# Two-layer decoder on one core: the input in halves, ScalarE's weight sums, a 16-bit key/value bias, and the first stages' side work placed anew

## What was changed

- The input arrives in two transfers of four tiles, and VectorE's first statistics, the first norms and the second half's statistics are interleaved by halves. The transfers are ordered anew: the key/value bias ahead of the context, the second projection's weights and `ctx_sb` behind the feed-forward weights.
- TensorE waits for half of the constants, runs 16 matmuls whose results nobody reads, and 10 more after the second projection.
- The key/value bias row is in all 128 partitions of `bkvr`. Partitions from 64 on have their own upper 16 bits (`bkv_hi`, read in place with a stride) taken off, and those from 96 on once more, so that partitions 0, 64 and 96 hold three 16-bit parts of it; `first3` has ones in these three rows. One bf16 matmul with `first3` stands for the two float32 ones.
- All eight key/value tiles come before the second projection, in two PSUM banks by turns.
- The sums of the weights' magnitudes are ScalarE's, as activations with an accumulated output, between its first copies of key/value tiles; the clamps are GpSimd's; VectorE does the four score products that it had shared with GpSimd, and sums each query's scores behind its products.
- GpSimd zeroes the four pads after the first norm's factors; VectorE's constants for the sixth step come after the second norm. Some semaphores are merged.

```diff
         bkvr = sb("bkvr", [P, 2 * D])
+        first3 = sb("first3", [P, P], BF16)
+        third = sb("third", [P, 1])
...
         VI = sb("VI", [P, NT, D], F16)
+        bkv_hi = bkvr[:, :].bitcast(BF16).rearrange("p (c a) -> p c a", a=2)[:, :, 1]
...
         SUB_READY, P_READY = 10, 13
+        W_SCRATCH = [A[:, 8192 + 2048 * i:10240 + 2048 * i] for i in range(2)]
...
         def _(sp):
-            sp.dma_start(X[:, :, :], x_in.rearrange("b (j p) d -> p (b j) d", p=P)).then_inc(S["x_loaded"], 16)
+            x_tiles = x_in.rearrange("b (j p) d -> p (b j) d", p=P)
+            sp.dma_start(X[:, 0:4, :], x_tiles[:, 0:4, :]).then_inc(S["x_loaded"], 16)
+            sp.dma_start(X[:, 4:NT, :], x_tiles[:, 4:NT, :]).then_inc(S["x2_loaded"], 16)
             sp.dma_start(wqkvT[:, :, :], wqkvT_in.rearrange("(k p) c -> p k c", p=P)).then_inc(S["w0_loaded"], 16)
-            sp.dma_start(wprojT[:, :, :], wprojT_in.rearrange("(k p) c -> p k c", p=P)).then_inc(S["w0_loaded"], 16)
+            sp.dma_start(bkvr[:, :], row(bkv_in)).then_inc(S["bkv_loaded"], 16)
...
             sp.dma_start(wkv5[:, :, :], wkv_in.rearrange("(k p) c -> p k c", p=P)).then_inc(S["ctx_loaded"], 16)
-            sp.dma_start(bkvr[:, :], row(bkv_in)).then_inc(S["ctx_loaded"], 16)
-            sp.dma_start(ctx_sb[:, :, :], ctx_in.rearrange("b (j p) d -> p (b j) d", p=P)).then_inc(S["ctx_loaded"], 16)
...
             sp.dma_start(w2stage, w2T_in.rearrange("(k p) c -> p k c", p=P)).then_inc(S["w2_loaded"], 16)
+            sp.dma_start(wprojT[:, :, :], wprojT_in.rearrange("(k p) c -> p k c", p=P)).then_inc(S["wp_loaded"], 16)
+            sp.dma_start(ctx_sb[:, :, :], ctx_in.rearrange("b (j p) d -> p (b j) d", p=P)).then_inc(S["wp_loaded"], 16)
...
             norm_rstd(0)
+            for pad in (wupq[:, :, :, :], wupk[:, :, :, :], wuv[:, :], woT4[:, :, :]):
+                g.memset(pad, 0.0).then_inc(S["pads_ready"], 1)
...
             g.memset(kpart[:, :, :, 3, :].rearrange("p t h d -> p (t h) d"), 0.0).then_inc(S["pads_ready"], 1)
-            score_products(pool, g, 1, S["prod1_ready"], range(2, 3))
-            score_products(pool, g, 0, S["prod1_ready"], range(3, 4), range(2, 4))
-            score_products(pool, g, 1, S["prod1_ready"], range(3, 4))
+            score_products(pool, g, 1, S["prod1_ready"], range(2, 4))
...
             value_products(pool, g, 1, S["prod1_ready"])
-            done = 22
+            done = 20
...
                     done += 1
+            pool.wait_ge(S["wabs_ready"], 2)
...
             norm_rstd(1, 1, 2)
+            for w, (stage, dst) in enumerate(((w1stage, w1t), (w2stage, w2t))):
+                pool.wait_ge(S["wq_step"], w + 3)
+                g.tensor_scalar(dst[:, :, :], stage, 1.0, -1.0, ALU.min, ALU.max).then_inc(S["w_ternary"], 1)
...
             w_flat = [w1stage.rearrange("p k c -> p (k c)"), w2stage.rearrange("p k c -> p (k c)")]
-            for t in range(NT - 2):
+
+            def weight_size(w):
+
+                act.wait_ge(S[("w1_loaded", "w2_loaded")[w]], 16)
+                a.activation(W_SCRATCH[w], w_flat[w], ACT.Abs, accum_out=wsum[:, w:w + 1]).then_inc(S["wabs_ready"], 1)
+
+            weight_size(0)
+            copy_kv(0)
+            weight_size(1)
+            for t in range(1, NT):
                 copy_kv(t)
-                if t == 3:
-                    copy_T(1, 0, 0)
-                if t in (3, 4):
-                    act.wait_ge(S["wscale_ready"], 2)
-                    a.activation(w_flat[t - 3], w_flat[t - 3], ACT.Identity, scale=wrec[:, t - 3:t - 2], bias=roundc[:, 0:1]).then_inc(S["wq_step"], 1)
...
-
-            for s in range(1, NT):
+                if t in (4, 5):
+                    act.wait_ge(S["front_step"], 6)
+                    a.activation(w_flat[t - 4], w_flat[t - 4], ACT.Identity, scale=wrec[:, t - 4:t - 3], bias=roundc[:, 0:1]).then_inc(S["wq_step"], 1)
+            for s in range(NT):
...
                                  accum_out=sum2[:, i % 2, e:e + 1]).then_inc(S["exp2_ready"], 1)
-            a.activation(VABS[:, 0:NT - 2, :], KV[:, 0:NT - 2, D:2 * D], ACT.Abs).then_inc(S["vabs_ready"], 1)
-            for t in range(NT - 2, NT):
-                copy_kv(t)
-            act.wait_ge(S["kv_copied"], NT)
-            a.activation(VABS[:, NT - 2:NT, :], KV[:, NT - 2:NT, D:2 * D], ACT.Abs).then_inc(S["vabs_ready"], 1)
+            a.activation(VABS[:, :, :], KV[:, :, D:2 * D], ACT.Abs).then_inc(S["vabs_ready"], 1)
...
             T = nc.tensor
-            pe.wait_ge(S["const_ready"], 18)
+            pe.wait_ge(S["const_ready"], 9)
...
+            keep_warm(7, 16)
+            pe.wait_ge(S["const_ready"], 18)
...
                     if s == 1:
-                        pe.wait_ge(S["w0_loaded"], 32)
+                        pe.wait_ge(S["w0_loaded"], 16)
                     project(0, s - 1, s - 1, 2 + (s - 1) % 2, wqkvT, 384, S["qkv_psum"], S["qkv_ready"], s - 2)
-            pe.wait_ge(S["ctx_loaded"], 64)
+            pe.wait_ge(S["ctx_loaded"], 32)
+            pe.wait_ge(S["front_step"], 4)
...
-                if 2 <= t < NT - 2:
+                if t >= 2:
...
                     T.matmul(ps[:, kv_bank(t), :], ctxT[:, k, t * P:(t + 1) * P], wkv5[:, k, :], start=(k == 0), stop=False)
-                T.matmul(ps[:, kv_bank(t), :], onesf[0:1, :], bkvr[0:1, :], start=False, stop=True).then_inc(S["kv_psum"], 1)
-
-            for t in range(NT - 2):
+                T.matmul(ps[:, kv_bank(t), :], first3[:, :], bkv_hi, start=False, stop=True).then_inc(S["kv_psum"], 1)
+
+            for t in range(NT):
...
                 project_kv(t)
-                if t == 3:
-                    to_T(1, 0, AT[:, 0, :], S["prod0_ready"], 9)
-            pe.wait_ge(S["wscale_ready"], 1)
-            pe.wait_ge(S["kv_copied"], NT - 2)
-            for s in range(1, NT + 1):
+            pe.wait_ge(S["front_step"], 5)
+            pe.wait_ge(S["kv_copied"], NT)
+            pe.wait_ge(S["wp_loaded"], 32)
+            for s in range(NT + 1):
...
                     t = PARITY_ORDER[s]
-                    ready, count = {1: ("prod1_ready", 13), 3: ("prod1_ready", 23), 5: ("prod1_ready", 25)}.get(t, ("at_ready", (0, 1, 2, 3, 0, 0, 0, 4)[s]))
+                    ready, count = {0: ("prod0_ready", 11), 1: ("prod1_ready", 11), 3: ("prod1_ready", 21), 5: ("prod1_ready", 23)}.get(t, ("at_ready", (0, 1, 2, 3, 0, 0, 0, 4)[s]))
...
+            keep_warm(0, 10)
...
-            for t in range(NT - 2, NT):
-                project_kv(t)
...
             v = nc.vector
-            dve.wait_ge(S["const_ready"], 18)
...
                     if n == 0:
-                        dve.wait_ge(S["x_loaded"], 16)
+                        dve.wait_ge(S["x_loaded" if s < 4 else "x2_loaded"], 16)
...
-            for s in range(NT + 1):
+            for s in range(4):
                 norm_stats(0, s, 0)
-            norm(0)
-
-            v.tensor_reduce(same6[:, :], identf[:, :].rearrange("p (e c) -> p e c", e=8), AX.X, ALU.add).then_inc(S["const6_ready"], 1)
-            v.tensor_reduce(low6[:, :], identf[:, :].rearrange("p (h c) -> p c h", c=8), AX.X, ALU.add).then_inc(S["const6_ready"], 1)
-            v.tensor_reduce(high6[:, :], identf[:, :].rearrange("p (e c) -> p c e", e=8), AX.X, ALU.add).then_inc(S["const6_ready"], 1)
-            dve.wait_ge(S["const6_ready"], 3)
-            v.tensor_copy(spread6[:, :].rearrange("p (h c) -> p h c", h=16), high6[:, :].unsqueeze(2).to_broadcast([P, 16, 8])).then_inc(S["const6_ready"], 1)
-            score_products(dve, v, 0, S["prod0_ready"], range(0, 2))
-            dve.wait_ge(S["w1_loaded"], 16)
-            v.tensor_reduce(wsum[:, 0:1], w1stage.rearrange("p k c -> p (k c)"), AX.X, ALU.add, apply_absolute_value=True).then_inc(S["wabs_ready"], 1)
-            score_products(dve, v, 0, S["prod0_ready"], range(2, 3))
-            dve.wait_ge(S["w2_loaded"], 16)
-            v.tensor_reduce(wsum[:, 1:2], w2stage.rearrange("p k c -> p (k c)"), AX.X, ALU.add, apply_absolute_value=True).then_inc(S["wabs_ready"], 1)
-            score_products(dve, v, 0, S["prod0_ready"], range(3, 4), range(0, 2))
-            for j in range(2):
-                for iq in range(4):
-                    off = iq * (iq + 1) // 2
-                    if j == 0:
-                        dve.wait_ge(S["prod0_ready"], min(off + iq + 1, 8))
-                    if (j, iq) == (0, 3):
-                        dve.wait_ge(S["prod1_ready"], SHARED)
-                    if j == 1:
-                        dve.wait_ge(S["prod1_ready"], off + iq + 1 + (2 if iq == 3 else 0))
-                    v.tensor_reduce(SC[:, j * 4 + iq, 0:iq + 1, :], prod[j][:, off:off + iq + 1, :].rearrange("p s (h d) -> p (s h) d", d=HD),
-                                    AX.X, ALU.add).then_inc(S["step1"], 1)
+            dve.wait_ge(S["stats_ready"], 4)
+            v.bn_aggr(mv[:, 3, :], stats[:, 3, :]).then_inc(S["aggr_ready"], 1)
+            for t in (4, 5, 6):
```

(78 more changed lines are left out.)

4 lines of the change are left out of this document (1 added, 3 removed).

## What the kernel has to compute

```python
x = x + L0_attn(layernorm(x))            # causal attention, 16 heads of 16, 4 key/value heads
x = x + L0_xattn(layernorm(x), ctx)      # softmax(ctx^T x / 16), then ctx times it
x = x + L0_ffn(layernorm(x), w1, w2)     # both products with quantized operands:
#   activations: round(x * 127 / max|x|);  weights: clip(round(w / mean|w|), -1, 1) * mean|w|
x = x + L1_attn(x, ...)                  # causal attention with low-rank projections
x = x + L1_xattn(x, ctx, ...)            # kv = ctx @ Wkv + bkv; q, k, v and probabilities quantized
x = x + L1_ffn(x, ...)                   # 64 outputs of a router, 32 experts, 8 of them for a row
```

## Where the time went without the edit

| what | value |
|---|---|
| median of 3 runs | 571.26 us (570.69 to 577.84) |
| the profiled execution, its own time | 572.61 us |
| its span | 570.9 us |
| busy: PE, DVE, ACT, POOL | 445.7, 431.9, 322.7, 250.2 us |

### Its profile

One profiled execution on the slowest core, in us unless ns is written; L12 is line 12 of the kernel. 1 busy time (PEld: TensorE's weight loads), 2 busy tenths in 40 slices (PEclk: granted clock), 3 DMA queues, 4 the chain that ended last, 5 costly groups with the idle time before them and its releaser, 6 DMA issues.

```text
span 570.9 us, 10775 instructions
## 1 busy us (share of the span) xinstructions
PE 445.7 (78%) x3776; PEld 280.1 (49%) x3776; DVE 431.9 (76%) x892; ACT 322.7 (57%) x607; POOL 250.2 (44%) x367
## 2 busy tenths in 40 slices
PE   2999796677888888578888777787787877877775
PEld 1534562445555566244444444444434436766664
DVE  4697799889689877999999897999798753412246
ACT  1333434545578456488897887889795114434430
POOL 5645210005089466022536263543312148888860
PEclk9996897999899999898999999999799999999999
DMA  8760000000004202299999999999999978995456
GB/s 283 223 242 0 1 2 1 0 1 2 0 1 113 38 1 30 47 181 171 176 191 179 186 180 174 172 181 193 178 185 155 296 229 206 267 229 94 87 84 209
DMA packets 186149, 74.03 MB, mean 130 GB/s; under 512 B 159120, under 2 KB 183632, under 8 KB 186096
## 3 DMA queue, kind: packets, MB, share of 16 engines
q1 hardware_dynamic: 179968, 64.30, 54.2%
q0 software_dynamic: 5040, 8.00, 7.7%
q10 hardware_dynamic: 1088, 1.05, 0.6%
HBM read 27.69 MB, written 7.88 MB: 62 GB/s over the span
## 4 chain that ended last, share of the span: by engine, by line
PE 31%; DVE 23%; issue 16%; POOL 12%; ACT 9%; DMA 7%; SPq 0%; POOLq 0%; DVEq 0%; ACTq 0%
DVE nm L1739 5%; DMA A<-A 5%; DVE AT L1554 5%; ACT A L876 5%; POOL A L675 4%; PE ps L938 3%; POOL sums L685 3%; PE ps L955 3%; PE ps L1129 2%; PE ps L1204 2%; PE ps L1013 2%; PE ps L956 2%; PE ps L1117 2%; PE ps L1031 1%; ACT A L768 1%
## 5 line engine op out<-in xcount | busy, mean ns | idle before, releaser
L876 ACT ACTIVATE A<-ps,b,sq 128x1024 int16<-128x1024 f32 x128 | 153.6, 1205 | 39.2 <-DVE b L1746 24.8
L1739 DVE TENSOR_REDUCE nm<-ps 128x1 f32<-128x1024 f32 x128 | 152.6, 1211 | 6.9 <-PE ps L1204 6.6
L1204 PE MATMUL ps<-big,ctx_sb 128*128 128x512 bf16 x256 | 80.6, 398 | 33.0 <-ACT A L876 30.0
L1214 PEld LDWEIGHTS ps<-VI,A 128*128 128x128 f16 x1024 | 41.5, 97 | 53.6 <-DMA A<-A 34.3
L619 POOL TENSOR_SCALAR b<-nm,sq 128x1 f32<-128x1 f32 x61 | 16.3, 267 | 109.7 <-DVE nm L1739 100.8
L1214 PE MATMUL ps<-VI,A 128*128 128x16 f16 x1024 | 45.2, 170 | 13.7 <-DMA A<-A 13.0
L1811 DVE TENSOR_TENSOR AT<-AT,ps 128x128 f32<-128x128 f32 x32 | 9.2, 288 | 59.0 <-ACT AT L892 48.7
L1204 PEld LDWEIGHTS ps<-big,ctx_sb 128*128 128x128 bf16 x256 | 18.8, 100 | 57.7 <-ACT A L876 44.3
L675 POOL DMA_INDIRECT A<-x_rows,slot_token x32 | 34.9, 1091 | 23.7 <-DVE big L1731 14.2
L685 POOL DMA_INDIRECT sums<-XN,slot_token x24 | 38.7, 1614 | 8.1 <-issue 7.0
L1322 PE MATMUL ps<-A 128*128 128x128 f32 x256 | 34.8, 279 | 3.8 <-issue 1.8
(11 more groups left out here) (305 smaller groups left out, 1044.9 us busy)
## 6 DMA issues: line engine op xcount, KB each, us to landing
A<-in SPq DMA_DIRECT2D x32, 256.0 KB
A<-in SPq DMA_DIRECT2D x32, 128.0 KB
A<-in SPq DMA_DIRECT2D x2, 1024.0 KB, 14.3
sums<-zeros SPq DMA_DIRECT2D x4, 512.0 KB, 5.0
A<-A SPq DMA_TRANSPOSE x128, 3.3
X<-in SPq DMA_DIRECT2D x1, 1024.0 KB, 6.0
big<-in SPq DMA_DIRECT2D x1, 1024.0 KB, 8.7
ctx_sb<-in SPq DMA_DIRECT2D x1, 1024.0 KB, 13.0
```

The source lines that it names most:

```text
L876: a.activation(Y5[:, n % YB, :], ps[:, 2 * ((n + 1) % 3):2 * ((n + 1) % 3) + 2, :], ACT.Exp, scale=sq5[:, q, h:h + 1], bias=b5[:, n % 4:n ...
L1204: done = T.matmul(ps[:, 2 * ((n + 1) % 3) + c, :], QT5[:, q % 2, h // 2, h % 2, :], KT5[:, h // 2, c * 512:(c + 1) * 512], start=True, sto ...
L1214: done = T.matmul(ps[:, 6 + q % 2, h * HD:(h + 1) * HD], PT5h[:, m % YB, k, :], VI[:, k, h * HD:(h + 1) * HD], start=(k == 0), stop=(k == 7))
L1739: v.tensor_reduce(nm5[:, n % 4:n % 4 + 1], ps[:, 2 * ((n + 1) % 3):2 * ((n + 1) % 3) + 2, :].rearrange("p a c -> p (a c)"), AX.X, ALU.max, ...
```

## Forecast, written ahead of the run

Up to 60 us a chain of stages (X's load, TensorE projections, VectorE scores, key/value tiles) was taken to set the end; 10 + 1.2 + 2.4 - 1 = 12.6 us gave 559 us, range 553.5 to 566.

## Measured

Run time went down by 1.0%.

| | before | changed |
|---|---|---|
| median of 4 runs | 573.0 us (570.69 to 577.84) | 567.6 us (563.86 to 569.06) |
| ratio, 95% interval | | 0.9895 (0.9848 to 0.9943) |
| the traced execution's span | 570.9 us | 564.5 us |

The kernel became 5.4 us faster, about 1%; 12.6 us were predicted, and the time lies above the stated range.

A forecast was written before the change was run, and what follows sets the result against it.

The forecast's parts named there:

- the two stages behind the front were to bring 2.6 us: Context step and feed-forward: 1.2 us from a warmer start, 2.4 us from the late key/value tiles, less 1 us.
- clamps on GpSimd have slack: Weight clamps moved to GpSimd: claimed to have slack there; no separate time was counted for them.
- the 2.4 us counted for two late key/value tiles: Before the feed-forward: two late tiles and the copies behind them leave the path; VectorE's norm and quantizing take over; 2.4 us.
- the front's 10 us: Up to the second projection's end: earlier input, warmer clock, sums on ScalarE, shorter bias matmuls; 10 us taken.
- The context step was to gain 1.2 us: Cross attention: starts with TensorE's clock warmer, gaining 1.2 us.
- 8 to 11 us earlier: Second projection loop's end: waits for VectorE's sums, no longer for TensorE; 8 to 11 us earlier, 10 taken.
- The colder start of the feed-forward: Feed-forward: starts colder because the late tiles had kept TensorE busy; 0.5 to 1 us back.
- The later stages kept what they were given: Stages the change leaves alone: claimed to keep all of the 12.6 us.
- The rival that the prediction named: TensorE at half clock through second projection loop and early feed-forward: gives back 8 us, 567 us; within 2% had 0.40.

## Looking back

### Why the prediction was wrong

The kernel got faster by 5.4 us (573.0 to 567.6 us, ratio 0.9895, interval 0.9848 to 0.9943) and not by the 12.6 us that the prediction had summed up. The main cause of the gain is the front: the eight key/value tiles, whose bias is now one 16-bit matmul of 0.39 us instead of a float32 pair of 1.12 (1.07 in the chain of waits), end at 36.8 us, before VectorE has the attention sums at 40.3, where the six that stood there had ended at 46 to 50 us, so that the second projection no longer waits for them. With the float32 pair put back alone the kernel took 574.7 us, as much as before the change (ratio 1.0031).

The miss has a part that experiments show and a part that rests on few traces. Shown: the two stages behind the front were to bring 2.6 us and took 3.7 back, by the same trace that the prediction was read from. Two steps of the prediction failed there: "clamps on GpSimd have slack" (with nothing but the two clamps given back to VectorE the whole took 561.8 us), and the 2.4 us counted for two late key/value tiles that never set the time. The other part is that the front's 10 us were read from one execution with a long stretch of half clock, which five further traces of that kernel and its close relatives do not have. (A stage's end is told here by the start of VectorE's last residual addition in it.)

- **The context step was to gain 1.2 us; it lost 1.6.** From the projection's end to the context step's it took 22.1 us instead of 20.5. "Clamps on GpSimd have slack" was true of GpSimd only: while it clamped, VectorE's last four norms took 4.62 us instead of 1.38. With the clamps moved to GpSimd alone, in the kernel before, the norms took 4.63 us and the step 23.0 us. With the clamps given back to VectorE in the changed kernel the norms took 1.38 us, the step 19.0 us, and the whole 561.8 us (ratio 0.9788, 0.9737 to 0.984): so the forecast gain of a warmer start, 1.2 us, did come, as 1.5 us and with none of the step at half clock where the kernel before had 3.4 us, and the clamps more than ate it. With the clamps merely held back until the norms were over, they slowed the next copy and scaling instead (1.26 us for 0.23, 1.18 for 0.17), while reductions kept their 0.68 us. The Trainium skill, "SBUF — State Buffer", section "Who interferes with whom", says that VectorE and GpSimd share one pair of SBUF ports, held for a whole instruction, and that `copy` and `tensor_scalar` can need it while `tensor_reduce` does not; these rows agree. The four constants behind the norms added 1.1 us more as long as the clamps were on GpSimd; with the clamps on VectorE the step took 19.0 us wherever they stood.
- **The front was taken at 10 us; against other traces it is worth about 5.** The term that was mis-sized is the second projection's end "8 to 11 us earlier". In the trace that was read, TensorE's clock fell to half at 40 us, just behind its wait for the first attention tile, and stayed there for 13.6 us, through two key/value tiles and into the projection; bias pairs took 2.00 us instead of 1.07. In two more traces of the same kernel, and in three of close relatives, it stayed at half for 3.4 us, and the projection's last residual started at 55.6 to 56.2 us instead of 60.92. In the changed kernel it started at 50.65. So 10.3 us against that trace, as forecast, and 5.2 against the others (a mean of 55.86 in the four without further matmuls in that stage); ten traces with the new front have a mean of 51.15, which makes it 4.7. The mechanism was right: earlier input, warm first matmuls, sums on ScalarE and shorter bias were each seen, the softmax's sums starting 6.4 us earlier against the trace that was read. The size was right only against an execution that happened to be slow there.
- **The 2.4 us for the two late key/value tiles were not on the path.** They did hold up the feed-forward's first copy, and its first weight matmul came 1.8 us earlier relative to the step before. But the next thing that VectorE needs comes in its own order, after it has quantized all rows: the first GELU maximum came 11.7 us behind the context step before, after, and with the tiles put back (the whole then took 566.1 us, no more than the changed kernel's 567.6). A wait on an engine was counted without asking what the engine behind it was doing meanwhile.
- **The colder start of the feed-forward, taken at 0.5 to 1 us back, is not shown to be the change's.** The stage took 51.0 us after, 17 us of it at half clock, and 48.9, 52.4 and 49.6 us in three traces of before, with 7, 17 and 10 us at half clock. Eight traces of the new order without added matmuls there have a mean of 51.7 us (49.7 to 54.2), five of the old order 50.5 (48.9 to 52.4): a loss of the size forecast, smaller than the spread. With dummy matmuls in both of TensorE's waits the clock stayed up and the stage took 48.4 us in the changed kernel and 49.4 in the kernel before.
- **The later stages kept what they were given**, as predicted: 440.8 us after, 440.6, 440.5 and 441.5 us before.
- **The sum stays open by some 3 us.** Against the usual front the stages give 5.2 - 1.6 - 0.7 (the feed-forward's 51.0 against a mean of 50.3 in the three traces of before) or 2.9 us, and 1.9 us with the means over more traces; that is less than the measured 5.4 us with its interval from 3.3 to 8.7 us (573.0 times 0.0057 and 0.0152). Against the one trace that was read they give 6.4 us (570.9 less 564.5). So either the long half clock is not as rare as six traces make it look, or the runs that were only timed differ elsewhere; no run here decides it. The rival that the prediction named, half clock in the second projection and the early feed-forward, gave its price nearly to the us (567), but that was luck: the projection met 3.4 us of half clock, no more than five of the six traces with the old front, and the feed-forward's 17 us cost some 2.5 us (51.0 against 48.4), not 8 in all.

What also stays open: why kernels with added dummy matmuls in the feed-forward took 444 to 450 us from there to the end in four of five traces, where others took 438 to 443. Matmuls cut to a thirty-second of the columns did so too (447.3 us), but that was the slowest of their four executions, and the difference arises over 100 us behind the last dummy, so that chance is as good an answer.

### What to carry to other kernels

Before a gain is counted from one trace, look whether the cost in it is the rule: an engine's clock that is down for 13 us behind a gap of 1.2 us is an event to trace a second time, and the terms that rest on it should go into the range and not into the sum. Moving work from VectorE to an idle GpSimd is not free for VectorE: ask what VectorE runs in the same microseconds, and prefer to leave a short operation (1.22 us) where it hides behind TensorE. A wait that ends an engine's idle time is worth only what the next engine in the chain was waiting for, too.

### What the runs showed of the hardware

- A single GpSimd pass over 128 x 2048 float32 (1.9 us) holds up VectorE's copies and scalings beside it (a copy of 128 x 128 from 0.23 to 1.26 us, a scaling of 128 x 2 from 0.17 to 1.18 us) and leaves its reductions alone (0.68 us).
- At the same wait of the same program, behind a gap of 1.24 to 1.46 us, TensorE's granted clock came back from half to full by 43 us in two executions and past 53 us in a third, though TensorE was busy for 11.1 of the 12 us from 39 to 51 us in that one.
- The feed-forward's length follows the time that TensorE spent at half clock in it, over the traces of this case: 48.4 to 49.4 us with none, 48.9 to 51.8 with 7 to 10 us, 49.7 to 52.4 with 14 to 20 us, 54.2 us with 27.
- A float32 bias of a single row is not cheap on TensorE: its pair of matmuls took 1.12 us, beside 1.9 to 2.0 us for the whole product over 256 rows that it completes. As three bf16 parts in one matmul of 128 rows, read in place with a stride, it took 0.39 us, and a tile came every 1.95 us instead of 2.96.
